# Expert biases in a mixture-of-experts stage: bias products on TensorE against broadcast rows added by VectorE

**Profile.** One profiled execution on the slowest core, in us unless ns is written; L12 is line 12 of the kernel. 1 busy time (PEld: TensorE's weight loads), 2 busy tenths in 40 slices (PEclk: granted clock), 3 DMA queues, 4 the chain that ended last, 5 costly groups with the idle time before them and its releaser, 6 DMA issues.

```text
span 3922.0 us, 58031 instructions
## 1 busy us (share of the span) xinstructions
PE 3761.0 (96%) x18456; PEld 2670.6 (68%) x18457; DVE 1676.2 (43%) x2983; ACT 1435.5 (37%) x3094; POOL 1606.6 (41%) x1655
## 2 busy tenths in 40 slices
PE   7999999999999999999999999999948999999998
PEld 6778787777778787777778787777735444444443
DVE  3454535444454535444454535444475222222222
ACT  2444444433444444433444434334301222222222
POOL 3443434433343534433343434433332444444444
PEclk9999999999999999999999999999968999999999
DMA  4000000000000000000000000000022455665331
GB/s 150 11 15 16 11 15 14 15 13 13 21 11 15 14 12 14 15 13 15 19 11 15 14 12 14 15 13 15 5 78 71 106 134 139 176 151 136 74 75 32
DMA packets 103188, 167.78 MB, mean 43 GB/s; under 512 B 12513, under 2 KB 56911, under 8 KB 102499
## 3 DMA queue, kind: packets, MB, share of 16 engines
q0 software_dynamic: 29936, 63.53, 8.2%
q1 hardware_dynamic: 73075, 101.50, 8.1%
HBM read 125.02 MB, written 48.32 MB: 44 GB/s over the span
## 4 chain that ended last, share of the span: by engine, by line
PE 87%; DVE 5%; DMA 3%; issue 2%; ACT 2%; POOL 1%; SPq 0%; POOLq 0%; DVEq 0%; ACTq 0%
PE ps_k L1161 13%; PE ps_dve L1284 11%; PE ps_act L1235 11%; PE ps_s L1351 11%; PE ps_act L1111 9%; PE ps_act L1087 8%; PE ps_s L1226 8%; PE ps_dve L1298 4%; PE ps_k L1373 3%; PE ps_dve L1373 3%; PE ps_dve L1120 2%; DMA out<-o_tile,scatter_now 2%; PE ps_dve L1320 1%; PE ps_dve L1087 1%; PE ps_s L1349 1%
## 5 line engine op out<-in xcount | busy, mean ns | idle before, releaser
L709 ACT ACTIVATE kT<-ps_act 128x361 f32<-128x361 f32 x512 | 241.3, 473 | 690.2 <-PE ps_act L1087 690.2
L1351 PE MATMUL ps_s<-w_ring,xT_tile 128*128 x1056 | 490.3, 607 | 0.0
L577 POOL TENSOR_TENSOR p_inv<-p_sum,minus_one 100x2 f32<-100x2 f32 x256 | 198.2, 774 | 700.8 <-ACT probs L744 699.2
L1284 PE MATMUL ps_dve<-wo_sb,oT 128*100 128x512 f32 x1024 | 444.8, 592 | 0.7 <-DVE oT L950 0.7
L877 DVE TENSOR_REDUCE s_max<-ps_s 100x2 f32<-100x722 f32 x256 | 231.9, 906 | 435.1 <-PE ps_s L1226 435.1
L1161 PE MATMUL ps_k<-wk_lo,ctxT_hi 128*128 128x512 f32 x768 | 375.9, 490 | 21.4 <-DVE oT L950 15.0
L670 POOL DMA_INDIRECT out<-o_tile,scatter_now x132 | 210.5, 1595 | 411.6 <-issue 277.0
L581 POOL TENSOR_TENSOR probs<-probs,p_inv 100x722 f32<-100x722 f32 x256 | 367.2, 1435 | 20.1
L1226 PE MATMUL ps_s<-kT,qT 128*100 128x361 f32 x1024 | 357.5, 471 | 10.3 <-ACT probs L744 5.9
L1111 PE MATMUL ps_act<-xT,wq_sb 128*128 128x200 f32 x2048 | 362.9, 336 | 0.7 <-DVE xT L843 0.7
L915 DVE TENSOR_REDUCE k_ss<-kn 128x12 f32<-128x1536 f32 x128 | 224.4, 1753 | 321.6 <-ACT kn L758 320.6
(11 more groups left out here) (185 smaller groups left out, 6371.3 us busy)
## 6 DMA issues: line engine op xcount, KB each, us to landing
w_ring<-in_L_ffn_w_gate SPq DMA_DIRECT2D x32, 512.0 KB, 3.9
w_ring<-in_L_ffn_w_up SPq DMA_DIRECT2D x32, 512.0 KB, 5.1
w_ring<-in_L_ffn_w_down SPq DMA_DIRECT2D x32, 512.0 KB, 6.6
ctx_whole<-in_ctx SPq DMA_DIRECT2D x32, 256.0 KB, 2.7
x_in<-in_x SPq DMA_DIRECT2D x32, 200.0 KB
x<-in_x SPq DMA_DIRECT2D x32, 200.0 KB
out<-x SPq DMA_DIRECT2D x32, 200.0 KB
xn_rows<-xn SPq DMA_DIRECT2D x32, 200.0 KB
```

The costliest lines, as they stand in the source:

```text
L709: act.activation(dst, src(bank), ACT.Copy, **({} if scale is None else {"scale": scale}))\
L1284: last = mm(bank[0:SQ, :], oT[:, h, :], wo_sb[:, h, :], start=(h == 0), stop=(h == H - 1))
L1351: last = mm(ps_gu[:, r, :], xT_tile[:, r, c, :], wr[:, ds(w + c * 2 * F, 2 * F)], start=False, stop=(c == MC - 1))
```

**Timings so far.**

- time, median of three: 3923.14 us (3916.88 to 3926.41)
- profiled execution: its span: 3922.0 us
- TensorE busy over the span: 96%
- VectorE, ScalarE, GpSimd busy: 43%, 37%, 41%
- first transpose of the expert tiles starts at: 2981.93 us
- in the stretch 3100 to 3200 us: TensorE, VectorE, ScalarE, GpSimd busy: 98.96, 24.08, 28.91, 45.66 us of 100
- DMA share in the stretches of 100 us from 3100 to 3800 us: 0.41 to 0.63
- granted TensorE clock in these stretches: 0.98 to 1.00
- eviction of the transposed hidden tile (L787): 0.384 us each
- VectorE's minimum of the gate values (L1057) and product of the hidden tile (L1064): 0.424 and 0.425 us each

**Reference program.**

```python
topk_logits, topk_idx = jax.lax.top_k(logits, K)
topk_weight = softmax(topk_logits)
order = jnp.argsort(topk_idx.reshape(-1))
xt, gid = jnp.repeat(x, K, axis=0)[order], topk_idx.reshape(-1)[order]
gate = jax.lax.ragged_dot(xt, w_gate, group_sizes) + b_gate[gid]
up = jax.lax.ragged_dot(xt, w_up, group_sizes) + b_up[gid]
gate = jnp.minimum(gate, 7.0)
up = jnp.clip(up, -7.0, 7.0)
activated = (up + 1.0) * (gate * sigmoid(1.702 * gate))
outs = jax.lax.ragged_dot(activated, w_down, group_sizes) + b_down[gid]
y = sum over k of (outs * topk_weight)
```

**Change tried.** The biases of an expert are no longer multiplied by ones. Each expert's three bias rows are broadcast by DMA over 128 partitions into a longer buffer of the weight ring (128 KB, 128 KB and 256 KB beside the 1.5 MB of weights). VectorE adds the gate and up biases from there while it reads the accumulator. ScalarE multiplies the down bias by the routing weight ahead of time, and the drain of the down products moves from ScalarE to VectorE, which multiplies by the routing weight and adds that share in one instruction. Splitting the biases, storing and reloading them go away. Shortened by declarations of semaphores and tiles:

```diff
@@ -168,7 +166,8 @@
         XB = 4
         NT += -NT % XB
         NB = 4
-        EW = MC * 2 * F + (F // 128) * DM
+        BW = MC * 2 * F + (F // 128) * DM
+        EW = BW + 2 * F + DM
         FC = F // 128
         moe = ExitStack()
 
...
@@ -414,6 +410,13 @@
 
         block = outer.enter_context(nc.Block())
 
+        wr = w_ring[:].rearrange("p b w -> p (b w)")
+
+        def where(eng, j):
+
+            return (eng.value_load(tile_tab[0:1, 0, ds(j, 1)], min_val=0, max_val=E - 1),
+                    eng.value_load(tile_tab[0:1, 1, ds(j, 1)], min_val=0, max_val=(NB - 1) * EW))
+
         def expert_tiles(eng, stage):
 
             stage(0, 0, (True, False, True))
...
@@ -485,8 +488,6 @@
 
             sp.wait_ge(top_ready, 2 * B)
             attention_stored(sp)
-            for part, src in ((slice(0, F), b_gate), (slice(F, 2 * F), b_up), (slice(2 * F, 2 * F + DM), b_down)):
-                sp.dma_start(b_nat[:, part], src).then_inc(bias_loaded, 16)
 
             def load_expert(e, buf):
 
...
@@ -495,20 +496,18 @@
                   .then_inc(w_loaded, 16)
                 sp.dma_start(gu[:, :, F:2 * F], w_up[ds(e, 1), :, :].rearrange("o (c p) n -> p (o c) n", p=128))\
                   .then_inc(w_loaded, 16)
-                sp.dma_start(w_ring[:, buf, MC * 2 * F:EW].rearrange("p (c n) -> p c n", c=FC),
+                sp.dma_start(w_ring[:, buf, MC * 2 * F:BW].rearrange("p (c n) -> p c n", c=FC),
                              w_down[ds(e, 1), :, :].rearrange("o (c p) n -> p (o c) n", p=128)).then_inc(w_loaded, 16)
-
-                sp.wait_ge(w_loaded, 48 * (e + 1))
+                for src, at, width in ((b_gate, 0, F), (b_up, F, F), (b_down, 2 * F, DM)):
+                    sp.dma_start(w_ring[:, buf, BW + at:BW + at + width],
+                                 src[ds(e, 1), :].rearrange("o n -> (o n)").partition_broadcast(128))\
+                      .then_inc(w_loaded, 16)
+
+                sp.wait_ge(w_loaded, 96 * (e + 1))
                 sp.sem_inc(sp_turns, 1)
 
             for e in range(NB):
                 load_expert(e, e)
-                if e == 0:
-                    sp.wait_ge(bias_step, 5)
-                    sp.dma_start(bias_dram, b_part[:]).then_inc(bias_stored, 16)
-                    sp.wait_ge(bias_stored, 16)
-                    sp.dma_start(b_rows[:], bias_dram.rearrange("e s n -> s e n")).then_inc(rows_loaded, 16)
-
             sp.sem_inc(o_full, 1)
             sp.wait_ge(ends_ready, 1)
             with sp.Fori(1, E // NB) as q:
...
@@ -636,18 +634,6 @@
             pool.dma_start(xn2_dram.rearrange("(b q) n -> q b n", q=SQ)[:, :, DM:DM + E], weight_of[:])\
                 .then_inc(weights_stored, 16)
 
-            pool.wait_ge(bias_loaded, 48)
-            pool.tensor_copy(b_part[:, 0, :], b_nat[:]).then_inc(bias_step, 1)
-            pool.wait_ge(bias_step, 1)
-            pool.tensor_tensor(b_rest[:], b_nat[:], b_part[:, 0, :], ALU.subtract).then_inc(bias_step, 1)
-            pool.wait_ge(bias_step, 2)
-            pool.tensor_copy(b_part[:, 1, :], b_rest[:]).then_inc(bias_step, 1)
-            pool.wait_ge(bias_step, 3)
-            pool.tensor_tensor(b_rest[:], b_rest[:], b_part[:, 1, :], ALU.subtract).then_inc(bias_step, 1)
-            pool.wait_ge(bias_step, 4)
-            pool.tensor_copy(b_part[:, 2, :], b_rest[:]).then_inc(bias_step, 1)
-
-
             pool.wait_ge(gathers_ready, 1)
 
             def gather(j, i):
...
@@ -791,14 +776,13 @@
                     act.activation(xT_tile[:, 1 - r, :, :].rearrange("p c n -> p (c n)"), ps_xT[:, 0:DM], ACT.Copy)\
                        .then_inc(xT_drained, 1)
                 if has[0]:
+                    e, w = where(act, j)
+                    act.wait_ge(w_loaded, 96 * e + 96)
+                    wait_for(act, o_drained, j - 1)
+                    act.activation(b_share[:, r, :], wr[:, ds(w + BW + 2 * F, DM)], ACT.Copy,
+                                   scale=x_tile[:, i % XB, ds(e + DM, 1)]).then_inc(share_ready, 1)
                     act.wait_ge(g_ready, j + 1)
                     act.activation(sig[:, r, :], g_min[:, r, :], ACT.Sigmoid, scale=1.702).then_inc(sig_ready, 1)
-                if has[1]:
-                    e = act.value_load(tile_tab[0:1, 0, ds(j - 1, 1)], min_val=0, max_val=E - 1)
-                    act.wait_ge(o_full, j + 1)
-                    wait_for(act, added, 16 * (j - 2))
-                    act.activation(o_tile[:, 1 - r, :], ps_o[1 - r][:], ACT.Copy, scale=x_tile[:, (i - 1) % XB, ds(e + DM, 1)])\
-                       .then_inc(o_drained, 1)
 
             act.wait_ge(xT_full, 1)
             act.activation(xT_tile[:, 0, :, :].rearrange("p c n -> p (c n)"), ps_xT[:, 0:DM], ACT.Copy)\
...
@@ -1051,16 +1035,29 @@
             def stage(j, i, has):
 
                 r = i % 2
+                if has[1]:
+                    e, _ = where(dve, j - 1)
+                    dve.wait_ge(o_full, j + 1)
+                    dve.wait_ge(share_ready, j)
+                    wait_for(dve, added, 16 * (j - 2))
+                    dve.scalar_tensor_tensor(o_tile[:, 1 - r, :], ps_o[1 - r][:],
+                                             x_tile[:, (i - 1) % XB, ds(e + DM, 1)], b_share[:, 1 - r, :],
+                                             ALU.mult, ALU.add).then_inc(o_drained, 1)
                 if not has[0]:
                     return
+                e, w = where(dve, j)
                 dve.wait_ge(gu_full, j + 1)
-                dve.tensor_scalar(g_min[:, r, :], ps_gu[:, r, 0:F], 7.0, None, ALU.min).then_inc(g_ready, 1)
-                dve.tensor_scalar(u_min[:, r, :], ps_gu[:, r, F:2 * F], 1.0, 8.0, ALU.add, ALU.min)\
+                dve.tensor_tensor(g_sum[:, r, :], ps_gu[:, r, 0:F], wr[:, ds(w + BW, F)], ALU.add).then_inc(g_added, 1)
+                dve.tensor_tensor(u_sum[:, r, :], ps_gu[:, r, F:2 * F], wr[:, ds(w + BW + F, F)], ALU.add)\
                    .then_inc(gu_drained, 1)
+                dve.wait_ge(g_added, j + 1)
+                dve.tensor_scalar(g_min[:, r, :], g_sum[:, r, :], 7.0, None, ALU.min).then_inc(g_ready, 1)
+                dve.wait_ge(gu_drained, j + 1)
+                dve.tensor_scalar(u_min[:, r, :], u_sum[:, r, :], 1.0, 8.0, ALU.add, ALU.min).then_inc(u_ready, 1)
                 dve.wait_ge(sig_ready, j + 1)
                 dve.tensor_tensor(glu[:, r, :], g_min[:, r, :], sig[:, r, :], ALU.mult).then_inc(glu_ready, 1)
                 dve.wait_ge(glu_ready, j + 1)
-                dve.wait_ge(gu_drained, j + 1)
+                dve.wait_ge(u_ready, j + 1)
                 dve.scalar_tensor_tensor(hid[:, r, :], u_min[:, r, :], -6.0, glu[:, r, :], ALU.max, ALU.mult)\
                    .then_inc(hid_ready, 1)
 
...
@@ -1328,36 +1325,27 @@
                     last = transpose(ps_xT[:, 128 * c:128 * c + 128], x_tile[:, i, 128 * c:128 * c + 128], 128)
                 last.then_inc(xT_full, 1)
 
-            wr = w_ring[:].rearrange("p b w -> p (b w)")
-            br = b_rows[:].rearrange("s e n -> s (e n)")
-
-            def where(j):
-
-                return (pe.value_load(tile_tab[0:1, 0, ds(j, 1)], min_val=0, max_val=E - 1),
-                        pe.value_load(tile_tab[0:1, 1, ds(j, 1)], min_val=0, max_val=(NB - 1) * EW))
-
             found = []
 
             def stage(j, i, has):
 
                 r = i % 2
                 if has[0]:
-                    e, w = found.pop() if i else where(j)
-                    pe.wait_ge(w_loaded, 48 * e + 48)
+                    e, w = found.pop() if i else where(pe, j)
+                    pe.wait_ge(w_loaded, 96 * e + 96)
                     pe.wait_ge(xT_drained, j + 1)
                     wait_for(pe, gu_drained, j - 1)
-                    mm(ps_gu[:, r, :], ones3[:], br[:, ds(e * (2 * F + DM), 2 * F)], start=True, stop=False)
                     for c in range(MC):
                         last = mm(ps_gu[:, r, :], xT_tile[:, r, c, :], wr[:, ds(w + c * 2 * F, 2 * F)],
-                                  start=False, stop=(c == MC - 1))
+                                  start=(c == 0), stop=(c == MC - 1))
                     last.then_inc(gu_full, 1)
                 if not has[1]:
-                    found.append(where(j + 1))
+                    found.append(where(pe, j + 1))
                 else:
 
-                    eb, wb = where(j - 1)
+                    _, wb = where(pe, j - 1)
                     if has[2] and i < XB - 1:
-                        found.append(where(j + 1))
+                        found.append(where(pe, j + 1))
                     pe.wait_ge(hid_ready, j)
                     wait_for(pe, hT_drained, j - 1)
                     for c in range(FC):
...
@@ -1367,15 +1355,13 @@
                     transpose_tile(j + 1, (i + 1) % XB)
                 if has[1]:
                     wait_for(pe, o_drained, j - 2)
-                    mm(ps_o[1 - r][:], ones3[:], br[:, ds(eb * (2 * F + DM) + 2 * F, DM)], start=True, stop=False)
```

(25 more changed lines are left out.)

**Forecast.** The prediction took a VectorE-TensorE loop of about 6.55 us a tile as the bound, against 6.83 before: 37 us saved, less 15 us for DMA, about 22 us faster, 3901 us, range 3860 to 3938.

**Effect.** Slower: a run takes 2.4% more time than it did.

The changed kernel took 4014.03 us (median of four, 4007.98 to 4016.55) against 3924.36 us: a ratio of 1.0238, 95% interval 1.022 to 1.0256. It is 90 us slower, where the prediction said 22 us faster. The profiled execution has a span of 4006.1 us, 84.1 us over that of before.

What follows compares the result with a forecast made beforehand.

Steps and rivals of the forecast that it cites:

- TensorE's own tile: Expert tiles: without both bias products, 0.64 us, and with about 0.10 us returning, TensorE alone would need 6.30 us a tile.
- the wait for the evicted hidden tile: Down products wait for the transposed hidden tile, whose eviction the bias product used to cover: about 0.10 us a tile returns.
- The loop of VectorE and TensorE: VectorE drains one tile before adding the next tile's biases: a loop of about 6.55 us, longer than TensorE's own 6.30.
- its case for being slower: VectorE's register loads and scatter waits together add 0.5 us to the loop: 7.05 us a tile, about 3950 us; slower 0.20.
- The price of DMA: Each expert's load grows from 1.5 to 2.0 MB, and scatter waits on VectorE's drain delay the hidden tile: 15 us.
- The splitting of the biases: Ahead of the expert tiles: it lies beside the routing chain, not on it; no size given.

**Why the prediction was wrong.**

**The cause, outright.** The change has two costs of about equal size, each more than the 32 us that are gained when both are out of the way. First, VectorE now drains the down products of one tile before it adds the biases of the next, and between the two it loads the next tile's expert and buffer into registers, which shows 0.82 us a tile that nothing covers. An undisturbed tile rose from 6.84 to 7.29 us. With only these loads moved ahead of the wait for the down products, it took 6.46 us and the kernel 3947 us instead of 4014. Second, broadcasting 0.5 MB of bias rows with each expert makes the scatters and gathers of the tiles land later. With the broadcasts done once, for the first four experts alone, the changed kernel took 3963 us, 51 less; with the broadcasts added to the kernel before it took 3972 us, 52 more. With both costs taken out the kernel took 3887 us, 0.9925 of the kernel before. Some late rows are left in it: its mean tile took 6.77 us, its undisturbed one 6.45.

**TensorE's own tile.** The prediction took 0.64 us a tile out of TensorE's 6.83 us and gave 0.10 back for the wait for the evicted hidden tile, 6.30 us. With the register loads out of the way the tile was 6.38 us, with TensorE alone in the chain of waits. The step held; only that wait was 0.23 us rather than 0.10.

**The loop of VectorE and TensorE.** The prediction saw that VectorE's drain closes a loop with TensorE and gave it 6.55 us, from the durations of the instructions and 0.15 us of hand-offs. It was 7.29 us. The step that failed is the list itself: it counted instructions that the engine executes and not the ones that its queue executes between them. The diff shows them as the call of `where` behind the drain, which makes two calls of `value_load`. A load took 0.30 us here and its register arithmetic came on top, so the chain from the start of the drain to the first addition was 1.57 us, of which the drain covers 0.75. That the loop less these 0.82 us comes to 6.47, close to 6.55, is in part luck: from the first addition to the end of the hidden tile it took 2.35 us where the prediction's terms make 2.71 (the first minimum was 0.29 us, not 0.43, and the steps overlapped), and the other stretches took 0.3 us more together. And the loop without the loads was no longer than TensorE's own tile, as the 6.38 us show. The prediction had the loads only in its case for being slower, 0.5 us a tile together with the scatter waits, on top of the 6.55, which gave 7.05 us. That was too little: the loads alone show 0.82 us, and the mean of all tiles was 7.68.

**The price of DMA.** The prediction put 15 us on the larger loads, on the ground that the drain on VectorE would feel a scatter wait that ScalarE had hidden. The price was 51 us, and the ground was wrong: in the kernel before, with ScalarE's drain, the same broadcasts cost 52 us. What costs there is that small transfers land late while an expert's load is on its way. A gather took 3.7 to 3.8 us on the mean from issue to landing when the load queue was quiet. Beside a load (the load queue holding more than a tenth of the 16 DMA engines) it took 4.9 us in the kernel before, 6.0 with a plain transfer of 0.5 MB added to each load and 6.5 with the broadcasts added; in the changed kernel it took 6.8 us, and 4.6 with the broadcasts done once. With the broadcasts added to the kernel before, TensorE waited for the rows of 24 tiles, and the gather of each ran beside a load. All but one of these gathers had been issued at least 3.8 us before TensorE was ready, so at the quiet pace hardly any of these waits would have been there. The waits of the scatters for the one before rose too, from 88.8 to 174.8 us; where they also delayed the next gather's issue they made a wait longer, but by themselves they would have made hardly any.

Of the 46 us by which the stretch from the first hidden product to the last grew in the kernel before with the broadcasts added, 28 are TensorE's wait for rows; another 17 are TensorE busy for longer with the same products, 913 us instead of 896, at a granted clock of 0.98 instead of 1.00. The Trainium skill, page "DMA: Bandwidth & Descriptors", section "Issuing engines are not separate DMA queues", says that transfers started by different engines run on the same 16 DMA engines and interleave; the trace agrees, since only the sync engine's loads grew, by a third in bytes, and it was GpSimd's gathers that landed later. Nor were all bytes alike: one plain transfer of the same 0.5 MB cost 22 us. Why the broadcasts cost more than twice that stays open.

**The splitting of the biases.** The prediction held that it lay beside the routing chain. The traces speak against that: four products on VectorE that stand in the routing stage's chain of waits took 9.2 us while GpSimd split the biases and 4.9 us without, 4.3 us gained. This was read from the two traces and not tried by itself. The Trainium skill, page "SBUF — State Buffer", section "Who interferes with whom", says that a VectorE instruction with two inputs in SBUF contends with a GpSimd instruction that reads SBUF; the trace agrees, with 1.23 us for a product alone and up to 3.02 us beside GpSimd.

**What to carry to other kernels.**

When an engine takes over a step in a loop between engines, list what its queue does as well as what it executes: register loads and waits between two dependent instructions belong to the loop unless they can be issued while the engine would wait anyway. Here, moving two calls a few lines up was worth 67 us. Extra transfers are to be priced by who waits for other transfers on the same DMA engines, not by the mean share of these engines: 0.5 MB an expert cost 22 us in one form and 52 in another, in a kernel whose load queue held them for 16% of the stretch.

**What the runs showed of the hardware.**

A register load on VectorE's queue took 0.30 us, and the chain of two loads with their arithmetic and the waits around it took 1.57 us from the start of the drain to the start of the addition. ScalarE's queue makes the same two loads a tile (0.28 us each); in the changed kernel they do not stand in the chain of an undisturbed tile.

A small transfer beside a large one lands late, and the wait for it costs TensorE more than the wait. The timeline of the changed kernel, in an expert's load (start us, us, engine, line; in brackets the idle time before):

```profile
3448.39 0.33 SPq L502 DMA_DIRECT2D w_ring<-in_L_ffn_b_down  x1
...
3448.88 1.00 POOL L645 DMA_INDIRECT x_tile<-xn_rows,gather_now  x1 [0.83 <-POOL gather_now L642]
...
3456.41 1.12 PE L1084 MATMUL ps_act<-ident,x_tile 128*128 128x128 f32 x4 [3.14 <-DMA x_tile<-xn_rows,gather_now]
...
3457.32 3.62 PE L1360 MATMUL ps_dve<-w_ring,hidT 128*128 x4
```

The gather was issued 0.5 us after the last transfer of a load and took 7.5 us to land. After idle times of 0.98 and 3.14 us TensorE's down products took 3.62 us, where they take 1.98 in an undisturbed tile: the granted clock was 0.51 from 3457.3 to 3461 us, the lower of the two clock levels, 1.2 instead of 2.4 GHz. The granted clock of the changed kernel was 0.93 to 1.00 in the stretches of 100 us from 3100 to 3800 us, against 0.98 to 1.00 before; in the stretch from 3060 to 3880 us it was 0.97, and 1.00 with the biases broadcast once.
